# First edge stage of a four-layer GNN: bias folded into the radial basis, and the edge weight applied in the message instead of in the one-hot

### Which function is being tuned?

```python
rbf = exp(-(distances[:, None] - centers)**2 / (2 * width * width))          # 50 centres
cut = 0.5 * (cos(pi * distances / CUTOFF) + 1) * (distances <= CUTOFF)
W = (silu(rbf @ fw1 + fb1) @ fw2 + fb2) * cut[:, None]
messages = (h[src] @ pw + pb) * W
agg = segment_sum(messages, dst, num_segments=num_atoms)
```

### Which lines change?

A row of ones (row 64 of the basis) and the bias as row 64 of `fw1` put the bias into the first matmul, and `fw1` is halved once at the start of the stage; so the ScalarE pass `half` goes, the tanh reads PSUM, and so does VectorE's silu product. The weighted one-hot goes. The message is made tile by tile as (rows times `cut`) times filter, with `cut` as a scalar for each partition. The low code's one-hot is made by four operations with a scalar for each partition instead of one with broadcast operands.

```diff
-            def halves(j):
-                ...
-                act.activation(half[:, j.two, :], ps_hid[j.two][:], ACT.Identity, bias=col(k, COLS["half_fb1"]), scale=0.5).then_inc(s_half, 1)
...
-                act.activation(hid[:, j.two, :], half[:, j.two, :], ACT.Tanh).then_inc(s_tanh, 1)
+                act.activation(hid[:, j.two, :], ps_hid[j.two][:], ACT.Tanh).then_inc(s_tanh, 1)
...
-                wait(pe, s_half, j.g - 1)
-                pe.matmul(ps_hid[j.two][:], k.fw1[:], rbf[:, j.two, :], start=True, stop=True).then_inc(s_up, 1)
+                wait(pe, s_hid, j.g - 1)
+                pe.matmul(ps_hid[j.two][:], half_fw1[:], rbf[:, j.two, :], start=True, stop=True).then_inc(s_up, 1)
...
-                pe.wait_ge(s_weighted, j.g + 1)
                 pe.wait_ge(s_msg, j.g + 1)
                 for q in range(T):
-                    last = pe.matmul(ps_sum[j.two][:, W:2 * W], filt[:, j.two, q, :], weighted[:, j.slot, q, :], start=q == 0, stop=q == T - 1)
+                    last = pe.matmul(ps_sum[j.two][:, W:2 * W], filt[:, j.two, q, :], onehot[:, j.slot, q, :], start=q == 0, stop=q == T - 1)
...
-                dve.scalar_tensor_tensor(out=hid[:, j.two, :], in0=hid[:, j.two, :], scalar=1.0, in1=half[:, j.two, :],
+                dve.scalar_tensor_tensor(out=hid[:, j.two, :], in0=hid[:, j.two, :], scalar=1.0, in1=ps_hid[j.two][:],
                                          op0=ALU.add, op1=ALU.mult).then_inc(s_hid, 1)
...
-            def weigh(j):
-                ...
-                dve.tensor_tensor(weighted[:, j.slot], onehot[:, j.slot], k.cut[:, bass.ds(j.g * T, T)].unsqueeze(2).broadcast_to([P, T, W]),
-                                  ALU.mult).then_inc(s_weighted, 1)
...
-                dve.tensor_tensor(low[:, j.slot], k.low[:, bass.ds(j.g * T, T)].unsqueeze(2).broadcast_to([P, T, P]),
-                                  k.codes[:, 0:P].unsqueeze(1).broadcast_to([P, T, P]), ALU.is_equal).then_inc(s_code, 1)
+                for q in range(T):
+                    last = dve.tensor_scalar(low[:, j.slot, q, :], k.codes[:, 0:P], k.low[:, bass.ds(j.g * T + q, 1)], None, ALU.is_equal)
+                last.then_inc(s_code, 1)
...
-                dve.tensor_tensor(filt[:, j.two], filt[:, j.two], rows[:, u], ALU.mult).then_inc(s_msg, 1)
+                for q in range(T):
+                    last = dve.scalar_tensor_tensor(out=filt[:, j.two, q, :], in0=rows[:, u, q, :], scalar=k.cut[:, bass.ds(j.g * T + q, 1)],
+                                                    in1=filt[:, j.two, q, :], op0=ALU.mult, op1=ALU.mult)
+                last.then_inc(s_msg, 1)
...
             dve.memset(rbf[:], 0.0).then_inc(s_clear, 1)
+            dve.wait_ge(s_clear, 1)
+            dve.memset(rbf[BIAS_ROW:BIAS_ROW + 1], 1.0).then_inc(s_clear, 1)
+            dve.tensor_scalar(half_fw1[:], k.fw1[:], 0.5, None, ALU.mult).then_inc(s_clear, 1)
...
-        "fw1": np.concatenate([a["L0_gnn_fw1"], np.zeros((P - RBF, P), np.float32)]),
+        "fw1": np.concatenate([a["L0_gnn_fw1"], np.zeros((BIAS_ROW - RBF, P), np.float32), a["L0_gnn_fb1"].reshape(1, P),
+                               np.zeros((P - BIAS_ROW - 1, P), np.float32)]),
```

More of the change, by code:

```diff
@@ L44 @@
 RBF = 50
+BIAS_ROW = 64
 CUTOFF = 10.0
@@ L1686, in edges_filter_and_counts @@
         rbf = t.sb("rbf", [P, 2, GE])
-        half = t.sb("half", [P, 2, GE])
+        half_fw1 = t.sb("half_fw1", [P, P])
         hid = t.sb("hid", [P, 2, GE])
@@ L1690, in edges_filter_and_counts @@
         onehot = t.sb("onehot", [P, U, T, W])
-        weighted = t.sb("weighted", [P, U, T, W])
         low = t.sb("low_onehot", [P, U, T, P], BF16)
@@ L1700, in edges_filter_and_counts @@
         s_rows, s_dist, s_attr = k.gathered, t.sems("dist", 2), t.sems("attr", U)
[L1701 to L1704, removed]
+        s_sq, s_rbf, s_up, s_tanh, s_hid, s_down, s_biased, s_msg = (
+            t.sem(n) for n in ("sq", "rbf", "up", "tanh", "hid", "down", "biased", "msg"))
+        s_hot, s_code, s_tile, s_kept, s_sum, s_acc = (
+            t.sem(n) for n in ("hot", "code", "tile", "kept", "sum", "acc"))
         behind = 2
@@ L1742, in basis, with tanh @@
                 act.activation(rbf[0:RBF, j.two, :], rbf[0:RBF, j.two, :], ACT.Exp, scale=-1.0 / (2.0 * WIDTH * WIDTH)).then_inc(s_rbf, 1)
-            def halves(j):
+            def tanh(j):
                 if not j.exists:
@@ L1748, in halves @@
                 act.wait_ge(s_up, j.g + 1)
-                wait(act, s_hid, j.g - 1)
-                act.activation(half[:, j.two, :], ps_hid[j.two][:], ACT.Identity, bias=col(k, COLS["half_fb1"]), scale=0.5).then_inc(s_half, 1)
[L1752 to L1755, removed]
                 wait(act, s_down, j.g - 1)
-                act.activation(hid[:, j.two, :], half[:, j.two, :], ACT.Tanh).then_inc(s_tanh, 1)
+                act.activation(hid[:, j.two, :], ps_hid[j.two][:], ACT.Tanh).then_inc(s_tanh, 1)
             def kept(j, q):
@@ L1764, in kept @@
                 act.activation(k.counts[:, bass.ds(at, KEYS)], ps_count[q % 2][:, 0:KEYS], ACT.Copy).then_inc(s_kept, 1)
-            act.wait_ge(s_clear, 2)
+            act.wait_ge(s_clear, 4)
             squared(At(0, 0))
@@ L1770, in _ @@
             basis(At(0, 1))
-            halves(At(0, 0))
             tanh(At(0, 0))
@@ L1774, in _ @@
             basis(At(0, 2))
-            halves(At(0, 1))
             tanh(At(0, 1))
@@ L1781, in step @@
                 j = At(r, u)
-                halves(At(r, u, 2))
                 kept(j, 0)
@@ L1869, in hot @@
                                   k.iota[:].unsqueeze(1).broadcast_to([P, T, W]), ALU.is_equal).then_inc(s_hot, 1)
-            def weigh(j):
-                if not j.exists:
-                    return
-                dve.wait_ge(s_hot, j.g + 1)
-                dve.tensor_tensor(weighted[:, j.slot], onehot[:, j.slot], k.cut[:, bass.ds(j.g * T, T)].unsqueeze(2).broadcast_to([P, T, W]),
-                                  ALU.mult).then_inc(s_weighted, 1)
             def coded(j):
@@ L1903, in step @@
                 hidden(At(r, u, 2))
-                weigh(At(r, u, 1))
                 dve.wait_ge(s_down, j.g + 1)
@@ L1916, in _ @@
             coded(At(0, 0))
-            weigh(At(0, 0))
             hidden(At(0, 0))
```

### What does the profiler show before the change?

One profiled execution on the slowest core, in us unless ns is written; L12 is line 12 of the kernel. 1 busy time (PEld: TensorE's weight loads), 2 busy tenths in 40 slices (PEclk: granted clock), 3 DMA queues, 4 the chain that ended last, 5 costly groups with the idle time before them and its releaser, 6 DMA issues. The chain is left out here.

```text
span 3390.5 us, 76065 instructions
## 1 busy us (share of the span) xinstructions
PE 2907.5 (86%) x19027; PEld 2424.6 (72%) x19027; DVE 2297.8 (68%) x5290; ACT 1621.1 (48%) x2830; POOL 2216.4 (65%) x2173
## 2 busy tenths in 40 slices
PE   5888888699997988887799999988888887888885
PEld 3677666444455877877588888768878876888775
DVE  6999988663334555655677777767777776676676
ACT  4777777586653222222344444434333334444443
POOL 5777777232223777776477777467777756777775
PEclk9999999799997999999899999999999988888987
DMA  3444443000004767766699999788888868888884
GB/s 122 125 119 123 122 117 113 13 1 0 10 19 138 219 210 216 214 213 188 215 325 323 324 323 324 244 268 267 260 261 260 258 188 281 266 261 261 260 269 145
DMA packets 432233, 666.69 MB, mean 197 GB/s; under 512 B 70790, under 2 KB 206152, under 8 KB 431897
## 3 DMA queue, kind: packets, MB, share of 16 engines
q1 hardware_dynamic: 338970, 420.29, 37.1%
q0 software_dynamic: 93184, 245.50, 24.9%
HBM read 533.99 MB, written 131.53 MB: 196 GB/s over the span
## 5 line engine op out<-in xcount | busy, mean ns | idle before, releaser
L889 POOL DMA_INDIRECT g_in_rows<-t,g_in_idx x1664 | 1654.8, 994 | 669.8 <-issue 449.4
L2700 ACT ACTIVATE g_in_sig<-g_in_new 128x512 f32<-128x512 f32 x416 | 262.5, 631 | 1179.4 <-DVE g_in_new L2873 1168.6
L2744 PE MATMUL g_in_new<-g_in_dst_rows,g_in_onehot_t 128*128 128x256 f32 x1664 | 542.8, 409 | 85.0 <-ACT g_in_onehot_t L2687 78.0
L1505 POOL DMA_INDIRECT e_in_rows<-t,all_src x416 | 425.4, 1023 | 128.0 <-issue 125.6
L2873 DVE TENSOR_TENSOR g_in_new<-g_in_new,g_in_rows 128x512 f32<-128x512 f32 x416 | 286.1, 688 | 289.3 <-DMA g_in_rows<-t,g_in_idx 254.6
L963 PE MATMUL g_in_sum<-g_in_onehot,g_in_sig 128*128 128x64 f32 x3328 | 453.6, 281 | 0.0
L963 PE MATMUL g_in_sum<-g_in_onehot,g_in_gated 128*128 128x64 f32 x3328 | 431.0, 274 | 14.0 <-DVE gated_in_acc L990 14.0
L2747 PEld LDWEIGHTS g_in_new<-all_mats,g_in_e 128*128 128x128 f32 x2496 | 402.4, 203 | 38.7
L963 PEld LDWEIGHTS g_in_sum<-g_in_onehot,g_in_gated 128*128 128x128 f32 x3328 | 418.8, 197 | 14.8 <-DVE g_in_gated L2877 14.4
L963 PEld LDWEIGHTS g_in_sum<-g_in_onehot,g_in_sig 128*128 128x128 f32 x3328 | 418.8, 197 | 0.0
L2747 PE MATMUL g_in_new<-all_mats,g_in_e 128*128 128x128 f32 x2496 | 403.0, 287 | 0.0
(11 more groups left out here) (248 smaller groups left out, 4755.3 us busy)
## 6 DMA issues: line engine op xcount, KB each, us to landing
g_in_new_in<-new SPq DMA_DIRECT2D x416, 256.0 KB
new<-g_in_new_t SPq DMA_DIRECT2D x312, 256.0 KB
g_in_e_in<-in_attr_t SPq DMA_DIRECT2D x208, 256.0 KB
g_in_e_in<-e SPq DMA_DIRECT2D x208, 256.0 KB
e_in_attr<-in_attr SPq DMA_DIRECT2D x104, 256.0 KB
g_in_rows<-t,g_in_idx POOLq DMA_INDIRECT x1664
g_in_dst_rows<-t_dst SPq DMA_DIRECT2D x832, 32.0 KB
e<-g_in_e SPq DMA_DIRECT2D x104, 256.0 KB
```

The lines of the kernel that those rows point to most:

```text
L889: pool.indirect_dma_start(out=rows[:, u, q, :], out_offset=None, in_=table, in_offset=bass.IndirectOffsetOnAxis(ap=idx[:, u * T + q:u * T ...
L1505: pool.indirect_dma_start(out=rows[:, u, q, :], out_offset=None, in_=table, in_offset=bass.IndirectOffsetOnAxis(ap=k.src[:, g * T + q:g * ...
L2700: act.activation(sig[:, j.two], new[:, j.two], ACT.Sigmoid).then_inc(s_sig, 1)
L2744: pe.matmul(ps_new[j.two][:, 2 * n * P:2 * (n + 1) * P], onehot_t[:, j.two, n * P:(n + 1) * P], dst_rows[:, j.slot, :], start=True, stop=F ...
```

### How fast was the old version?

| | |
|---|---|
| median of 3 runs | 3401.32 us (3388.7 to 3402.68) |
| the profiled execution | 3392.65 us, span 3390.5 us |
| mean granted TensorE clock | 0.943 of full speed |
| busy, whole span | PE 2907.5 us, DVE 2297.8 us, ACT 1621.1 us, POOL 2216.4 us |
| the changed stage | 104 groups, from about 56 us to 616 us of the span |

### Faster or slower?

New time over old: 0.9955, so close to no change.

| | before | with the change |
|---|---|---|
| median of 8 runs | 3401.05 us (3388.7 to 3405.47) | 3385.73 us (3374.12 to 3396.89) |
| ratio, with its 95% interval | | 0.9955 (0.9934 to 0.9975) |
| span of the profiled execution | 3390.5 us | 3380.6 us |
| VectorE busy in the stage (56 to 617, 55.7 to 596 us) | 480.6 us | 492.3 us |
| ScalarE busy in the stage | 415.5 us | 354.3 us |

The kernel is 0.45% faster, 15.3 us in the medians. In the two profiled executions the next stage begins 21.3 us earlier. From there to the end the program takes 2772.6 us before and 2784.0 us after; that part has the same code in both, and it lay between 2773.8 and 2783.1 us in the profiled executions of the experiments, so the difference is taken as variation.

What follows compares the result with a forecast made beforehand. The prediction took GpSimd's gathers to bound the stage; 3401.3 us less about 4 (2.4 us of waiting, perhaps a microsecond or two at the stage's ends, against two small added operations) gave 3397 us, range 3381 to 3409 us.

Steps and rivals of the forecast that it cites:

- no change as the likeliest: Chances given for the whole kernel: the same 0.77, faster 0.15, slower 0.08.
- the sum: Whole kernel: 3401.3 less about 4, or 3397 us, from 2.4 us of waiting and perhaps a microsecond or two at stage ends.
- The gathers set the end of the stage: GpSimd's gathers bound the stage: 414 busy 423.3 us plus 126.2 us idle, 549.5 us of some 560.
- VectorE catching up at every stumble of the gathers: VectorE's waits on gathered rows, 17.4 us in all, read as catching up whenever GpSimd stumbles.
- The gathers keep their mean of 1.02 us, and all that the change does is off their path: GpSimd's gathers: mean 1.02 us with 0.30 us of issue still gives 5.3 us a group; relief elsewhere is off the path.
- VectorE's step falls to about 4.5 us: VectorE's work per group: from 5.04 us to about 4.5 us, guessing 0.5 us for low pieces, 0.8 us for message pieces.
- case for slower: VectorE: eight pieces at 0.29 us each make its step 5.56 us, past the gathers' 5.3 us; 3427 us; slower 0.08.
- A gain beyond the bound needs shorter gathers: GpSimd's gathers: mean 1.02 us, undisturbed 0.94 us; if VectorE's passes caused all that, 416 could give back about 30 us.

### Why the prediction held its range and missed the cause

Forecast were 3397 us, 4 us under the time before, in a range of 3381 to 3409 us, with no change as the likeliest; measured were 3385.73 us, a ratio of 0.9955, inside the range. That it lies there is owed to the width of the range: the main cause of the 15 us, shorter gathers, was given nothing in the sum.

**The gathers set the end of the stage: right.** Before, the 416 gathers with their issue take 551 us from the first start to the last. VectorE is at first about 13 us behind the gathers, catches up at its own pace of 5.09 us a group against their 5.25 us, and from about 467 us on waits for rows, 14 times, 17.4 us in all. The forecast read these waits as VectorE catching up at every stumble of the gathers; they come only once it has caught up for good. In the changed kernel this no longer holds: VectorE never waits for rows, and its own loop, 20.30 us for four groups, sets the pace.

**The gathers keep their mean of 1.02 us, and all that the change does is off their path: wrong, and this is the step that failed.** The mean was an undisturbed 0.94 us plus delays that VectorE caused. Where a gather started inside one of VectorE's long operations with two SBUF inputs, it ended 0.80 to 0.84 us after that operation, or after a later one of several that stood in a row. Low one-hot (the one of the low code), silu product and weighted one-hot stood in such a row, and a gather that came late in the first took 2.07 us. The change replaces the first by operations with one SBUF input and a scalar, lets the second read PSUM, and drops the third. The mean of a gather fell to 0.967 us; 416 times the 56 ns is 23 us, and the gathers' span fell by 23.1 us. Of that, about what VectorE had waited for rows reached the end of the stage: its time from the first message to the last fell by about 17.5 us, and the first message starts 2.1 us earlier.

**That this is the main cause, and not VectorE's or ScalarE's shorter work, was shown by changing VectorE's order alone.** In the kernel before, with the carry one-hot moved ahead of the key one-hots, the low one-hot between the second and third of them, and no operation changed, the mean of a gather fell to 0.976 us and the kernel took 3377.47 us against 3398.86 us, a ratio of 0.9944 (0.9930 to 0.9958), at the same 20.36 us for four steps of VectorE. The low one-hot changed alone, which made VectorE's four steps 0.05 us longer, gave 0.9954; the bias part alone, which takes the silu product's second SBUF input away, gave 0.9943. Each of the three breaks the row at the low one-hot, and each is enough, although with the order alone or the low one-hot alone changed, silu product and weighted one-hot still follow each other without a gap. They do not add up: in each the gathers fall into one pattern per round of VectorE, 16 gathers in 20.25 to 20.41 us, and once VectorE does not wait for rows, shorter gathers save nothing more.

**VectorE's step falls to about 4.5 us: wrong in size.** It was sized by guesses of 0.5 us for the four low pieces and 0.8 us for the four message pieces. They take 0.73 us and 1.14 us, 0.18 us and 0.29 us a piece, and the step went from 5.09 us to 5.08 us. The message pieces cost just what the prediction's case for slower had assumed for all eight pieces, 0.29 us each; the message part alone, with the row of low one-hot and silu product left in place, made the kernel slower, 1.0034 (1.0020 to 1.0047). The case for slower failed as a whole because the low pieces did not cost as much and the weighted one-hot, 0.34 us from start to start, paid for most of the 0.45 us that the message grew by; the silu product's waits for ScalarE's tanh also fell, from 19.9 us to 8.0 us in all.

**A gain beyond the bound needs shorter gathers, up to 30 us if VectorE caused all of their excess: this was named, and it is what happened.** The sum gave it no part. The trace of before would have decided it: all ten gathers of 2.07 us and 17 of the 18 of 1.35 or 1.36 us start inside the low one-hot.

The Trainium skill, page "SBUF — State Buffer", section "Who interferes with whom", names the contention between a VectorE instruction with two SBUF inputs and a GpSimd instruction that reads SBUF. The traces agree: 28 gathers held by the low one-hot took 1.61 us in the mean, while 30 that started inside the silu product, once it read PSUM, took at most 0.95 us. The same page of the Trainium skill, section "SBUF: two separate sides", calls the pair of ports that the two engines share an exclusive lock that is held for the whole instruction. The traces agree with that too: of the 90 gathers caught in the kernel before, 77 end 0.80 to 0.84 us after the operation that caught them.

What stays open: the gathers repeat a pattern in the kernel before too, 31 of them in 40.7 us, two rounds of VectorE that use 32, where the kernels that gained have 16 in each round. That the row at the low one-hot decides between the two was read from which kernels have it, and tested by breaking it three ways. But each of these changes also shifts the gathers against VectorE's loop, and that the row counts apart from such a shift is not shown. Nor is it measured how a waiting gather and VectorE's next operation are put in order: gathers that started 0.14 us into the low one-hot were released at its end (1.35 us), those that started 0.37 us into it only two operations later (2.07 us). Why the row of silu product and weighted one-hot did no harm alone is open as well.

### What carries over to other kernels?

When a gather on GpSimd bounds a stage, look at the spread of its duration before calling it fixed, and match the long ones with what VectorE runs at their start. In this stage it paid not to let long VectorE operations with two SBUF inputs stand in a row: put an operation with one SBUF input between them, use a scalar per partition for a broadcast operand, or read one input from PSUM. The gain ends where the other engine's own loop sets the pace. The order alone gave all of the gain here, while the rewritten operations cost VectorE 12 us more busy time (492.3 against 480.6 us).

### What was not expected of the hardware?

- A gather held by one operation with two SBUF inputs can be held through the next ones too, 2.07 us instead of 0.94 us, if they follow without a gap.
- GpSimd's gathers, 1.25 us apart when alone (16 in 20.0 us), fall in step with VectorE's loop by small holds, most of them of 0.08 to 0.19 us, and then run at its round of 20.25 to 20.41 us. They can also fall in step in a pattern that loses: 31 gathers in two rounds of 20.36 us, 5.25 us a group against VectorE's 5.09 us.
- Splitting a 128x512 pass into four pieces of 128x128 with a scalar per partition took 1.14 us instead of 0.69 us with two SBUF f32 inputs, and 0.73 us instead of 0.68 us for the one-hot with one f16 input.
